# A scan on three engines: GpSimd's product tied to VectorE's scan, a residual moved over a chunk's end, one table set for ScalarE

## The chip, the cores and the metric

The kernel runs on one core of a Trainium2 chip. The metric is the device time of one execution in microseconds (us). Before the change, three timed runs took 5510.24, 5513.22 and 5516.79 us; the median is 5513.22 us. A profiled execution, read below, took 5513.36 us.

The engines are TensorE (PE in the rows; PEld is its weight load), VectorE (DVE), ScalarE (ACT) and GpSimd (POOL); SyncE (SP) issues the transfers. They share the on-chip memory SBUF; PSUM, the accumulator memory, is reached by all but GpSimd here.

## What is computed

A tower of four transformer-like layers over 32 images of 65 tokens, 1024 wide. Each layer is h = h + attn(layernorm(h)), then h = h + ffn(layernorm(h)). The change concerns mostly the "attention" of layer 2, a selective state-space scan, here cut to what matters:

```python
xp = jnp.einsum('bld,rd->blr', x, x_proj_w)          # dt_in (32), B (16), C (16)
dt = jax.nn.softplus(jnp.einsum('blr,dr->bld', dt_in, dt_proj_w) + dt_proj_b)
dA = jnp.exp(dt[..., None] * A)                      # A = -exp(A_log), 1024 x 16
dBx = dt[..., None] * B[:, :, None, :] * x[..., None]
def step(h, inp):
    h = dA_t * h + dBx_t
    y = jnp.einsum('bdn,bn->bd', h, C_t)
y = jnp.moveaxis(ys, 0, 1) + D * x
```

Around it stand a softmax attention (layer 0), a routed feed-forward with top-2 experts (layer 0), a binding attention (layer 1), a routed feed-forward (layer 1), a feed-forward with a Fourier term (layer 2), a grouped softmax attention (layer 3) and a feed-forward with low-rank mixtures (layer 3).

## The kernel before

The tokens are cut in NC = 8 chunks of 4 images (260 columns), held in SBUF with the 1024 features as 8 tiles of 128 partitions. Each stage is a loop over the 8 chunks; in every stage the layer norm of the next chunk is computed beside the current chunk's work. Every engine has its own program, written out by hand; the engines meet at semaphores, and a helper class `Steps` counts an engine's finished operations in a stage, so that `V.at("hc3_1", c)` is the count at which VectorE has finished that operation of chunk c, and `V.prev` the same of the chunk before.

The scan stage (the block from L1515) works in 32 units per chunk, one for each feature tile m (0 to 7) and each quarter q (0 to 3) of the 16 states; a unit is 128 partitions by 4 states by 260 columns (1040). Unit i passes through four engines:

- GpSimd multiplies dt*x by B into one of four SBUF buffers (`bx`, L1532). It waits until TensorE has read the unit that used the buffer four units earlier.
- ScalarE writes exp(dt*A) to PSUM, four instructions for the four states (`da`, L1587), when the scan two units earlier is done.
- VectorE runs the recurrence (`scan`, L1553): one operand in PSUM, the other in the SBUF buffer. Then it multiplies the buffer by C in place (`hc`, L1560); there both operands are in SBUF.
- TensorE adds the four states into one PSUM bank by multiplying with the identity (`y`, L1624, eight instructions a unit). A tile begins with the product of the skip weight D (L1621).

When all four quarters of a tile are summed, VectorE adds the bank to the residual stream: for tiles 0 to 6 behind the first scan of the next tile (`res`, L1557), for tile 7 at the end of the chunk, ahead of the next chunk (L1571). TensorE can begin the next tile only after that. VectorE also does parts of the next chunk's layer norm: the subtraction of the mean behind unit 3 (L262), three short steps and a product behind unit 11 (L271, L274, L277, L285), and the softplus ends and the product dt*x behind units 29 and 30 (L1443, L1449). TensorE sums for the mean and the variance behind units 0 and 6 (L311). VectorE's loop runs over pairs of chunks, so it goes back three times.

A layer norm takes the root by ln and exp on ScalarE (L294, L297), followed by VectorE's three steps (L271 to L277). ScalarE loads a table set before a function that the current set lacks; in the program before, each such load was placed automatically, ahead of L294, L297, L1438 and L1587.

## Time and profile before

| what | value |
|---|---|
| timed runs | 5510.24, 5513.22, 5516.79 us |
| profiled execution, span | 5513.36 us, 5511.6 us |
| busy: TensorE, VectorE, ScalarE, GpSimd | 4203.3, 3674.6, 1594.4, 1312.7 us |
| mean granted TensorE clock | 0.786 of 2.4 GHz |
| table loads at L294, at L297, at L1587, at L1438 | 65, 65, 12, 9; 1283 ns each |

The span is the time from the first to the last instruction; the profiled execution took 1.8 us more. Busy time is summed over the whole program, whose stages have different limits, so the table alone does not say what the end waits for: the page's slices show VectorE at 9 tenths or more only about the middle of the program, where the scan stage lies, and TensorE near that in most other stages. In the rows below, times are in us unless marked ns; a row of a timeline gives the start, the duration, the engine, the line and the operation, and in brackets how long the engine was idle before it and what ended that.

### The profile page before, as it was taken

The numbers are of one execution on the slowest core, as the hardware profiler recorded it, in microseconds if no ns is written. First come the engines' busy times: TensorE is split into PE (matmuls) and PEld (weight loads), VectorE is DVE, ScalarE is ACT, GpSimd is POOL, SyncE is SP. The second block draws the span as 40 slices with busy tenths as digits, with TensorE's granted clock in tenths as the row PEclk, the third lists the DMA queues.
The fourth block names the chain that finished last, engine by engine and source line by source line (L and its number), as shares of the span: only waits on it lengthen the run. The fifth ranks groups of instructions, "written<-read, shape, count | busy, mean of one in ns | idle before, by whom it ended". The sixth has DMA issues, their size and how long they took to land. (4 is left out here: it accounts for less than half of the span.)

```text
span 5511.6 us, 86241 instructions
## 1 busy us (share of the span) xinstructions
PE 4203.3 (76%) x34114; PEld 3293.0 (60%) x34114; DVE 3674.6 (67%) x3471; ACT 1594.4 (29%) x2746; POOL 1312.7 (24%) x678
## 2 busy tenths in 40 slices
PE   0289898888979766665777667666988888886888
PEld 0267776666768665653444444443767677775777
DVE  8855455455456667667999999997666665565544
ACT  1532222232221122223444443443122322232010
POOL 2232223233210000003554554552001121111000
PEclk9678887778879855667777887877997666776999
DMA  0400000000200000001000000001010000001000
GB/s 23 192 9 25 25 25 21 21 9 25 109 17 0 0 0 0 8 0 50 16 32 31 31 32 31 32 0 67 0 46 1 1 2 1 1 1 66 24 15 23
DMA packets 18173, 139.57 MB, mean 25 GB/s; under 512 B 3772, under 2 KB 4424, under 8 KB 6504
## 3 DMA queue, kind: packets, MB, share of 16 engines
q1 hardware_dynamic: 17896, 135.48, 6.4%
q8 instruction: 222, 3.64, 0.3%
q14 instruction: 55, 0.45, 0.0%
HBM read 109.65 MB, written 24.76 MB: 24 GB/s over the span
## 5 line engine op out<-in xcount | busy, mean ns | idle before, releaser
L325 PE MATMUL banks<-arena 128*128 128x260 bf16 x4864 | 1364.5, 281 | 168.6 <-DVE arena L379 102.5
L326 PE MATMUL banks<-arena 128*128 128x260 bf16 x4864 | 1355.6, 279 | 0.0
L327 PE MATMUL banks<-arena 128*128 128x260 bf16 x4864 | 1354.7, 279 | 0.0
L1624 PE MATMUL banks<-arena 128*128 128x260 f32 x2048 | 681.9, 494 | 320.8 <-DVE arena L1560 319.9
L1532 POOL TENSOR_TENSOR arena<-arena 128x1040 f32<-128x1040 f32 x256 | 664.6, 2613 | 907.2 <-PE banks L1624 498.4
L1624 PEld LDWEIGHTS banks<-arena 128*128 128x128 f32 x2048 | 478.4, 244 | 514.9 <-DVE arena L1560 415.8
L325 PEld LDWEIGHTS banks<-arena 128*128 128x128 bf16 x4864 | 478.3, 98 | 290.6 <-issue 153.0
L1553 DVE TENSOR_TENSOR_SCAN arena<-banks,arena 128x1040 f32<-128x1040 f32 x256 | 592.0, 2313 | 11.4 <-issue 7.9
L1587 ACT ACTIVATE banks<-arena 128x256 f32<-128x256 f32 x1024 | 426.3, 463 | 454.8 <-DVE arena L1553 454.7
L326 PEld LDWEIGHTS banks<-arena 128*128 128x128 bf16 x4864 | 484.9, 100 | 112.0 <-issue 0.9
L327 PEld LDWEIGHTS banks<-arena 128*128 128x128 bf16 x4864 | 477.4, 98 | 85.2
L1560 DVE TENSOR_TENSOR arena<-arena 128x1040 f32<-128x1040 f32 x256 | 515.6, 2014 | 8.8
L647 POOL TENSOR_TENSOR arena<-arena 128x260 f32<-128x260 f32 x208 | 144.2, 693 | 1328.3 <-DVE arena L640 487.6
L750 PE MATMUL banks<-arena 65*65 65x65 f32 x2048 | 326.0, 327 | 94.1 <-POOL arena L686 94.1
L739 PE MATMUL banks<-arena 65*32 65x65 f32 x4096 | 359.6, 315 | 46.1 <-ACT arena L710 18.8
L686 POOL TENSOR_TENSOR arena<-arena 65x1040 f32<-65x1040 f32 x128 | 273.0, 2132 | 381.4 <-DVE arena L677 381.4
L750 PEld LDWEIGHTS banks<-arena 65*65 65x65 f32 x2048 | 253.9, 223 | 152.8 <-issue 54.6
L710 ACT ACTIVATE arena<-banks 65x260 f32<-65x260 f32 x512 | 195.1, 384 | 468.7 <-PE banks L750 463.5
L739 PEld LDWEIGHTS banks<-arena 65*32 65x32 f32 x4096 | 251.5, 154 | 115.4 <-ACT arena L710 28.5
L629 DVE TENSOR_TENSOR arena<-banks,arena 128x260 f32<-128x260 f32 x208 | 88.7, 427 | 294.0 <-PE banks L655 293.4
L913 ACT ACTIVATE arena<-banks,arena 128x260 f32<-128x260 f32 x192 | 91.6, 477 | 639.9 <-PE banks L327 639.9
L262 DVE TENSOR_TENSOR arena<-arena,banks 128x2080 f32<-128x2080 f32 x65 | 150.5, 2316 | 133.5 <-PE banks L302 133.5
(227 smaller groups left out, 5679.6 us busy)
## 6 DMA issues: line engine op xcount, KB each, us to landing
arena<-bc_scratch SPq DMA_DIRECT2D x8, 4160.0 KB, 13.7
arena<-h_scratch SPq DMA_DIRECT2D x16, 1040.0 KB, 4.9
arena<-in_qkv_w SPq DMA_DIRECT2D x12, 1024.0 KB, 4.9
h_scratch<-arena SPq DMA_DIRECT2D x1, 8320.0 KB, 22.4
out_h<-arena SPq DMA_DIRECT2D x8, 1040.0 KB, 3.9
arena<-in_base_w SPq DMA_DIRECT2D x8, 1024.0 KB, 9.1
h_scratch<-arena SPq DMA_DIRECT2D x7, 1040.0 KB, 4.6
arena<-h_scratch SPq DMA_DIRECT2D x1, 7280.0 KB, 21.1
```

The costliest lines, as they stand in the source:

```text
L325: pe.matmul(out, w_of(k, 0), x_of(k, 0), start=first and k == 0, stop=False)
L326: pe.matmul(out, w_of(k, 0), x_of(k, 1), start=False, stop=False)
L327: mm = pe.matmul(out, w_of(k, 1), x_of(k, 0), start=False, stop=last and k == kts - 1)
L686: gp.tensor_tensor(s_buf[g % SB], s_buf[g % SB], heads16(rsum[g % SB]), ALU.mult).then_inc(G.done(f"norm{g}"), 1)
L710: a.activation(pt_buf[u % 2], PS[0:S, 5 + u % 2, 0:QT * S], ACT.Copy).then_inc(AC.done(f"pt{g}_{u}"), 1)
L739: mm = pe.matmul(out_of(u, j), v_of(u, j), pt_buf[u % 2][:, j * S:(j + 1) * S], start=True, stop=True)
L750: mm = pe.transpose(PS[0:S, 5 + u % 2, j * S:(j + 1) * S], s_buf[g % SB][:, j, u, :], const("ident", S)[:, 0:S])
L1532: g.tensor_tensor(st[i % ST], ux[:, m, :].unsqueeze(1).broadcast_to([P, UN, CT]), words(BC_AT + slot * BC_W + q * UW, UN, CT), ALU.mult).t ...
L1553: v.tensor_tensor_scan(st_flat[i % ST], da_flat[i % 2], st_flat[i % ST], 0.0, ALU.mult, ALU.add).then_inc(V.done(f"scan{m}_{q}"), 1)
L1560: v.tensor_tensor(st_flat[i % ST], st_flat[i % ST], words(BC_AT + slot * BC_W + SSM * CT + q * UW, UW), ALU.mult).then_inc(V.done(f"hc{m}_ ...
L1587: ins = a.activation(da[i % 2][:, k, :, 1:], x, ACT.Exp, scale=neg_a[:, m, q * UN + k:q * UN + k + 1])
L1624: mm = pe.matmul(y_ps, ident, st[i % ST][:, k, :], start=False, stop=q == NU - 1 and k == UN - 1)
```

## The change

Three edits. First, GpSimd's product of unit i also waits until VectorE has finished `hc` of unit i-2. Second, tile 7's residual of a chunk is taken behind the first scan of the next chunk (named `before` there); chunk 0 adds a bank that is set to zero in the setup, and the last chunk's residual stands after the loop with a semaphore of its own. Third, nine ScalarE programs begin by naming the table set that holds exp and ln together, and the automatic loads inside them are gone.

```diff
@@ nine ScalarE programs, among them the scan's
             def _(a):
+                a.preload_act_table_set("natural_log_exp_and_others")
@@ scan setup, VectorE
+                v.memset(y_ps, 0.0).then_inc(V.done("none"), 1)
@@ scan, the order of VectorE's steps
-                 [f"scan{m}_{q}"] + ([f"res{m - 1}"] if q == 0 and m else []) + [f"hc{m}_{q}"]] + [f"res{KT - 1}"])
+                 [f"scan{m}_{q}"] + ([f"res{m - 1}" if m else "before"] if q == 0 else []) + [f"hc{m}_{q}"]])
+        YV.layer(["last"], 1)
@@ scan, GpSimd
                         g.wait_ge(PE.sem, (PE.at if i >= ST else PE.prev)(f"y{mm_}_{qq_}", c))
+                        mm_, qq_ = units[i - 2]
+                        g.wait_ge(V.sem, (V.at if i >= 2 else V.prev)(f"hc{mm_}_{qq_}", c))
                         g.tensor_tensor(st[i % ST], ux[:, m, :].unsqueeze(1).broadcast_to([P, UN, CT]),
...
@@ scan, VectorE
-                            if q == 0 and m:
-                                v.wait_ge(PE.sem, PE.at(f"y{m - 1}_{NU - 1}", c))
-                                v.tensor_tensor(h_tile(c, m - 1), y_ps, h_tile(c, m - 1), ALU.add
-                                                ).then_inc(V.done(f"res{m - 1}"), 1)
+                            if q == 0:
+                                if m:
+                                    v.wait_ge(PE.sem, PE.at(f"y{m - 1}_{NU - 1}", c))
+                                    tile = h_tile(c, m - 1)
+                                else:
+                                    v.wait_ge(PE.sem, PE.prev(f"y{KT - 1}_{NU - 1}", c))
+                                    tile = h_tile(v.snap((c + NC - 1) & (NC - 1)), KT - 1)
+                                v.tensor_tensor(tile, y_ps, tile, ALU.add
+                                                ).then_inc(V.done(f"res{m - 1}" if m else "before"), 1)
...
-                        v.wait_ge(PE.sem, PE.at(f"y{KT - 1}_{NU - 1}", c))
-                        v.tensor_tensor(h_tile(c, KT - 1), y_ps, h_tile(c, KT - 1), ALU.add
-                                        ).then_inc(V.done(f"res{KT - 1}"), 1)
+                v.wait_ge(PE.sem, PE.at(f"y{KT - 1}_{NU - 1}", NC - 1))
+                v.tensor_tensor(h_tile(NC - 1, KT - 1), y_ps, h_tile(NC - 1, KT - 1), ALU.add
+                                ).then_inc(YV.done("last"), 1)
@@ scan, TensorE
-                                    pe.wait_ge(V.sem, V.prev(f"res{KT - 1}", c))
+                                    pe.wait_ge(V.sem, V.at("before", c))
```

GpSimd's program at the start of a chunk of the scan, before. The product is the TENSOR_TENSOR; `tensor_steps` counts TensorE, `vector_steps` VectorE.

```order
L1528 ISA [waits bc_loaded]
L1531 ISA [waits scan_input_vector_steps]
L1532 TENSOR_TENSOR arena<-arena 128x1040 [waits tensor_steps]
L1531 REGISTER_ALU
L1532 TENSOR_TENSOR arena<-arena 128x1040 [waits tensor_steps]
```

The same place in the changed program.

```order
L1535 ISA [waits bc_loaded]
L1538 ISA [waits scan_input_vector_steps]
L1540 ISA [waits tensor_steps]
L1541 TENSOR_TENSOR arena<-arena 128x1040 [waits vector_steps]
L1538 REGISTER_ALU
L1540 REGISTER_ALU [waits tensor_steps]
L1541 TENSOR_TENSOR arena<-arena 128x1040 [waits vector_steps]
```

The wait on TensorE has moved to an instruction ahead of the product, and the product itself waits for VectorE.

VectorE's program around the end of a pair's first chunk, before: u = dt*x (L1449), scan (L1553, printed as SCALAR_TENSOR_TENSOR), hc (L1560), the residual of tile 7 (L1571), and the next chunk's first scan and hc.

```order
L1449 TENSOR_TENSOR arena<-arena 128x2080
L1552 REGISTER_ALU
L1553 SCALAR_TENSOR_TENSOR arena<-banks,arena 128x1040
L384 REGISTER_ALU
L1560 TENSOR_TENSOR arena<-arena 128x1040
L1570 REGISTER_ALU
L1571 ISA
L1571 TENSOR_TENSOR arena<-banks,arena 128x260
L1549 ISA
L1552 REGISTER_ALU
L1553 SCALAR_TENSOR_TENSOR arena<-banks,arena 128x1040
```

The same place in the changed program (u is L1453, scan L1562, the residual L1571, hc L1574).

```order
L1453 TENSOR_TENSOR arena<-arena 128x2080
L1561 REGISTER_ALU
L1562 SCALAR_TENSOR_TENSOR arena<-banks,arena 128x1040
L384 REGISTER_ALU
L1574 TENSOR_TENSOR arena<-arena 128x1040
L1558 ISA
L1561 REGISTER_ALU
L1562 SCALAR_TENSOR_TENSOR arena<-banks,arena 128x1040
L1569 REGISTER_ALU
L1571 REGISTER_ALU x2
L1571 ISA
L1571 TENSOR_TENSOR arena<-banks,arena 128x260
```

The next chunk's scan now stands ahead of the residual, with three register operations for the tile's address behind it.

ScalarE's program at the end of a chunk of the binding attention (layer 1), before: ln at L294, exp at L297.

```order
L293 ISA
L294 ACT_TABLE_LOAD
L294 ACTIVATE arena<-banks,arena 128x260
L295 ISA
L297 ACT_TABLE_LOAD
L297 ACTIVATE arena<-arena 128x260
L1310 REGISTER_ALU
```

The same place in the changed program; a load stands once at the head of the block instead (L1312).

```order
L293 ISA
L294 ACTIVATE arena<-banks,arena 128x260
L295 ISA
L297 ACTIVATE arena<-arena 128x260
L1313 REGISTER_ALU
```

Both loads are gone from the loop.

## Rows read from the trace of the kernel before

**Rows 1.** Groups of instructions by line, scan stage: busy, mean ns | idle before, releasers.

```profile
L1532 POOL TENSOR_TENSOR arena<-arena 128x1040 f32<-128x1040 f32 x256 | 664.6, 2613 | 907.2 <-PE banks L1624 498.4 <-POOLq L1465 319.0 <-DVE arena L1449 89.3
L1560 DVE TENSOR_TENSOR arena<-arena 128x1040 f32<-128x1040 f32 x256 | 515.6, 2014 | 8.8
L1587 ACT ACTIVATE banks<-arena 128x256 f32<-128x256 f32 x1024 | 426.3, 463 | 454.8 <-DVE arena L1553 454.7
L1557 DVE TENSOR_TENSOR arena<-banks,arena 128x260 f32 x56 | 23.6, 421 | 19.4 <-PE banks L1624 19.4
L277 DVE SCALAR_TENSOR_TENSOR arena<-arena 128x260 f32<-128x260 f32 x8 | 9.6, 1203 | 0.3
L274 DVE SCALAR_TENSOR_TENSOR arena<-arena 128x260 f32<-128x260 f32 x8 | 8.6, 1081 | 0.3
L1571 DVE TENSOR_TENSOR arena<-banks,arena 128x260 f32 x8 | 3.4, 429 | 25.7 <-PE banks L1624 25.7
```

**Rows 2.** One line's instructions (hc, product, scan): duration ns min/median/max, first and last start.

```profile
L1560 DVE TENSOR_TENSOR arena<-arena x256: 1242/1592/3446, 2541.6 to 3804.0; 128x1040 f32<-128x1040 f32 x128
...
L1532 POOL TENSOR_TENSOR arena<-arena x256: 2375/2392/3412, 2536.4 to 3786.7; 128x1040 f32<-128x1040 f32 x128
...
L1553 DVE TENSOR_TENSOR_SCAN arena<-banks,arena x256: 2306/2311/2324, 2539.3 to 3801.6; 128x1040 f32<-128x1040 f32 x128
...
  issue: 7.9, 3
```

**Rows 3.** Timeline of VectorE, three hc inside a chunk.

```profile
2901.86 1.68 DVE L1560 TENSOR_TENSOR arena<-arena 128x1040 f32<-128x1040 f32 x1
...
2905.80 3.42 DVE L1560 TENSOR_TENSOR arena<-arena 128x1040 f32<-128x1040 f32 x1
...
2915.44 1.24 DVE L1560 TENSOR_TENSOR arena<-arena 128x1040 f32<-128x1040 f32 x1
```

**Rows 4.** Timeline of GpSimd, the same stretch.

```profile
2900.05 2.39 POOL L1532 TENSOR_TENSOR arena<-arena 128x1040 f32<-128x1040 f32 x1 [5.07 <-PE banks L1624]
2902.96 5.17 POOL L1532 TENSOR_TENSOR arena<-arena 128x1040 f32<-128x1040 f32 x2 [0.52 <-PE banks L1624]
2912.89 2.38 POOL L1532 TENSOR_TENSOR arena<-arena 128x1040 f32<-128x1040 f32 x1 [4.77 <-PE banks L1624]
```

**Rows 5.** Timeline of VectorE at the end of the first chunk.

```profile
2685.07 2.32 DVE L1553 TENSOR_TENSOR_SCAN arena<-banks,arena 128x1040 f32<-128x1040 f32 x1
2687.42 1.38 DVE L1560 TENSOR_TENSOR arena<-arena 128x1040 f32<-128x1040 f32 x1
```

**Rows 6.** Timeline of GpSimd at the same place.

```profile
2685.32 10.42 POOL L1532 TENSOR_TENSOR arena<-arena 128x1040 f32<-128x1040 f32 x4 [12.76 <-DVE arena L1449]
```

**Rows 7.** Timeline of TensorE in the scan: a sum for the norm, two units.

```profile
2725.32 3.67 PE L311 MATMUL banks<-arena 128*128 128x260 f32 x16
...
2742.13 2.03 PE L1624 MATMUL banks<-arena 128*128 128x260 f32 x8 [1.79 <-DVE arena L1560]
...
2929.21 3.65 PE L1624 MATMUL banks<-arena 128*128 128x260 f32 x8 [1.87 <-DVE arena L1560]
```

**Rows 8.** Timeline of ScalarE, end of a chunk of the binding attention.

```profile
2037.24 1.28 ACT L297 ACT_TABLE_LOAD   x1
2038.53 0.42 ACT L297 ACTIVATE arena<-arena 128x260 f32<-128x260 f32 x1
```

**Rows 9.** Timeline of VectorE, the same place.

```profile
2038.98 0.43 DVE L271 SCALAR_TENSOR_TENSOR arena<-banks,arena 128x260 f32<-128x260 f32 x1 [3.56 <-ACT arena L297]
```

**Rows 10.** Waits, binding attention (1920 to 2280): who for whom, us, times, longest.

```profile
DVE arena L271 <- ACT arena L297: 28.5, 8, 3.6
```

**Rows 11.** Timeline of ScalarE, end of the scan's setup.

```profile
2527.83 1.28 ACT L1438 ACT_TABLE_LOAD   x1
```

**Rows 12.** Waits, feed-forward of layer 2 (3850 to 4115).

```profile
DVE arena L271 <- ACT arena L297: 18.3, 8, 2.3
```

**Rows 13.** Busy times by stretch, that feed-forward: us, each engine's busy (count), clock, DMA.

```profile
3850.00:4115.00 265.00, 253.25 (x1810) 181.13 (x1808) 165.04 (x138) 51.03 (x51) 0.00 (x0) 0.98 0.03 13
```

More of the change, by code:

```diff
@@ L1124, in _ @@
                 def _(a):
+                    a.preload_act_table_set("natural_log_exp_and_others")
                     if base:
@@ L1309, in _ @@
             def _(a):
+                a.preload_act_table_set("natural_log_exp_and_others")
                 with a.Fori(0, NC) as c:
@@ L1399, in build @@
         XV = Steps(sem("scan_input_vector_steps"))
+        YV = Steps(sem("scan_last_residual_steps"))
         ln_open(LN_BY_TENSOR)
@@ L1461, in spread @@
                          ).then_inc(bc_in, 16)
-        V.layer(["neg", "zero0", "zero1"] + [f"diag{m}" for m in range(KT)], 1)
+        V.layer(["neg", "zero0", "zero1", "none"] + [f"diag{m}" for m in range(KT)], 1)
         AC.layer(["a"], 1)
@@ L1474, in _ @@
             def _(a):
+                a.preload_act_table_set("natural_log_exp_and_others")
                 a.wait_ge(w_in[4], 48)
@@ L1569, in _ @@
                                 dt_v(v, c + 1, 1 - slot)
-                        v.wait_ge(PE.sem, PE.at(f"y{KT - 1}_{NU - 1}", c))
-                        v.tensor_tensor(h_tile(c, KT - 1), y_ps, h_tile(c, KT - 1), ALU.add
-                                        ).then_inc(V.done(f"res{KT - 1}"), 1)
+                v.wait_ge(PE.sem, PE.at(f"y{KT - 1}_{NU - 1}", NC - 1))
+                v.tensor_tensor(h_tile(NC - 1, KT - 1), y_ps, h_tile(NC - 1, KT - 1), ALU.add
+                                ).then_inc(YV.done("last"), 1)
             @block.scalar
             def _(a):
+                a.preload_act_table_set("natural_log_exp_and_others")
                 with a.Fori(0, NC, 2) as even:
@@ L1637, in _ @@
                                 dt_p(pe, c + 1, i - 16)
-        for t in (V, AC, G, PE, XP, XA, XV):
+        for t in (V, AC, G, PE, XP, XA, XV, YV):
             t.close()
@@ L1700, in _ @@
             def _(a):
+                a.preload_act_table_set("natural_log_exp_and_others")
                 for u, unit in units:
@@ L1735, in _ @@
             def _(a):
+                a.preload_act_table_set("natural_log_exp_and_others")
                 with a.Fori(0, NC, 2) as even:
@@ L1860, in _ @@
             def _(a):
+                a.preload_act_table_set("natural_log_exp_and_others")
                 for u, unit in units:
@@ L2029, in _ @@
             def _(a):
+                a.preload_act_table_set("natural_log_exp_and_others")
                 for u, unit in units:
```

## The prediction

> **What bounds the kernel now.** I read the page first, then the groups by line in the scan stage, then one line's spread of durations, then timelines of VectorE, GpSimd and TensorE over the same microseconds, and last the waits of the stages that use the table loads.
>
> The scan stage is the longest that VectorE sets: its first scan starts at 2539.3, its last at 3801.6, which is 4.95 us for each of 256 units (1262.3 over 255) [rows 2]. Scan and hc hardly wait at all (8.8 us in all ahead of hc [rows 1], 7.9 ahead of the scan in the three loop turns [rows 2]), while GpSimd and ScalarE are idle for 907 and 455 us ahead of their main lines [rows 1].
>
> The reader should see one thing in the spread of durations [rows 2]: the scan takes 2306 to 2324 ns, always the same, but hc takes 1242 to 3446 ns, with a mean of 2014 [rows 1]. The operation is the same 256 times. The timelines of the two engines over the same stretch tell why [rows 3, 4]. At 2900.05 a GpSimd product starts and runs to 2902.44; the hc that starts at 2901.86 takes 1.68 us, 0.44 more than 1.24, that is, until 0.14 before the product's end it got nothing done. At 2902.96 two products run back to back to 2908.13; the hc of 2905.80 ends at 2909.22, which is 1.24 after 2907.98, again about 0.15 before the product's end. The product of 2912.89 is over at 2915.27, and the hc that starts at 2915.44 takes 1.24. So hc stands still while GpSimd multiplies, and the product stretches too (median 2392, up to 3412 ns [rows 2]). The scan, which has one operand in PSUM, runs beside products unharmed. GpSimd starts when TensorE has read the unit four back [rows 4], and about 2 us behind an hc is just where the next hc will be met.
>
> **GpSimd's wait on hc.** The product of unit i now starts when hc of unit i-2 ends, which is when scan i-1 starts. TensorE's wait (unit i-4) is over long before: it is two units, some 7 us, older. The trace already holds this very phase once per chunk. At a chunk's end GpSimd waits for VectorE's L1449, starts 0.25 us behind the start of the scan, and the hc behind that scan takes 1.38 us [rows 5, 6]: 0.14 more than 1.24. I take 1.38.
>
> In 8 of 32 units the residual (0.43) stands between scan and hc, so the product is over and hc costs 1.24. hc after: 256 x 1.24 + 24 x 8 x 0.14 = 317 + 27 = 344 us, against 515.6 [rows 1]. Term: **-171 us**. Bounds: no contention at all gives -198; a start that is later by as much again as the 0.25 seen gives 192 x 0.25 = 48 back, -123.
>
> A unit is then about 3.7 us (2685.07 to 2688.80 [rows 5]). The others fit beside it: a product of 2.39 started 0.25 behind the scan is ready at 2.64, a microsecond ahead of the scan that reads it; ScalarE's four exponentials take 4 x 0.46 = 1.9 at most [rows 1]; TensorE's unit 2.03 at full clock [rows 7].
>
> Two places lose. Behind unit 11 VectorE's L274 (both operands in SBUF) now meets the product that started 0.2 earlier and has to wait some 1.95 us, so L274 and L277 take 2 x 0.43 + 1.95 = 2.8 a chunk. They cost 8.6 + 9.6 = 18.2 now [rows 1], so they are hit already; 8 x 2.8 = 22.5. Term: **+4**. Behind unit 29 L1443 starts ahead of the product, so the product is the one that waits, and it has unit 30 to recover: 0.
>
> **The residual over the chunk's end.** VectorE waits 25.7 us in eight places at L1571 for TensorE's last unit [rows 1], 3.2 each. A scan of 2.31 now fills the first part of it, in seven of the eight: 7 x 2.34 = 16.4. Three of them also lie behind VectorE's loop turn, which costs 7.9 us in three [rows 2] today behind the residual and will then run while TensorE works; that hides the 0.9 or so left over in each, 2.6. Term: **-19**, bounds -16 and -25. The extra residual of chunk 0 and the setup's zeroing cost 0.43 and less: **+0.5**. What is late next is TensorE: the first product of the next tile now waits for a residual that stands one scan later, but it needs that unit's hc anyway, which comes later still.
>
> **Residuals inside a chunk.** With hc shorter, TensorE's unit has less time ahead of the residual: from the end of hc to the end of the next scan there are 2.26 us, and 2.03 plus some 0.06 fit if the clock is full. Behind unit 6 the 3.67 of the variance [rows 7] stands between two units; then unit 7 is late by about 2 us at its residual, 8 x 2 = 16, and I add 8 for units that a slow clock stretches. Together 24 against 19.4 now [rows 1]: **+5**. Bounds: 0 (-19) and every residual at half clock (next part but one).
>
> **The table loads.** They count only where VectorE waits for the exp of a layer norm. In the binding attention it does, 8 times, 28.5 us [rows 10]: ln ends, 1.28 us of table load, exp, then L271 at once [rows 8, 9]. The load in front of ln lies under ScalarE's wait for the variance. So 8 x 1.29 = **-10** us. In layer 2's feed-forward VectorE also waits, 18.3 us [rows 12], but TensorE is busy for 253 of 265 us [rows 13] and does not wait for it: 0, at the most -10. In the scan's setup the load ahead of the last ln is in a serial chain [rows 11]: **-1**. In the other stages the exp is early, and the new load at a block's head runs while ScalarE waits for its first input: 0.
>
> The Trainium skill (ScalarE: Activation LUTs, What ACT_TABLE_LOAD costs) puts a switch of sets at 1283 ns for the load and some 1380 ns of drain, 2.66 us together. The rows show 1.28 and an exp that begins 0.01 later, so no drain is to be seen here; by the page's price the binding attention would give 8 x 2.66 = 21 us, the setup 2.7, and the sum would be 5309 us, an estimate that I do not follow. The same skill (ScalarE activation tables: per-element evaluation and per-set limits) states that the table does not change what an instruction takes; no run shows an exp from the joint set yet.
>
> Sum: -171 + 4 - 19 + 0.5 + 5 - 10 - 1 = -191.5 on the profiled execution's 5513.4 (span 5511.6 and 1.8 around it): 5321.9. The median of the timed runs lies 0.1 lower: **5322 us**, 3.5% less.
>
> **Rivals.** *TensorE's clock.* A unit takes 2.03 us behind 1.79 of idle and 3.65 behind 1.87 of idle [rows 7]: the granted clock is at the upper of 2.4 and 1.2 GHz in the first and mostly at the lower in the second. After the change TensorE idles some 1.6 us in every unit. If it falls to the lower level there, each of 60 residuals inside the loop waits 3.65 + 0.06 - 2.26 = 1.45: 87 us in place of the 24 + 4 reckoned with, 5322 + 59 = 5381 us. For it: a mean clock of 0.79 today. Against: the idle gaps today are often over 3 us, these are short and regular, and a unit of 3.65 would leave no idle at all.
>
> *The stall is not GpSimd's, or the wait does not move the product.* If hc is slow for another reason, or TensorE's wait still ends last, only the other edits act: 5513.4 - 19 + 0.5 - 11 = 5484 us. For it: a wait of two semaphores is only put down to the last. Against: both stalls [rows 3, 4] end 0.14 to 0.15 ahead of a product's end, and the hc without a product is free.
>
> *Slower: the product loses its gap.* GpSimd gives up its lead of up to three units. If the product reaches memory later than the next hc, more than 2.26 us behind the hc that releases it, it must wait for that hc too, and the scan then waits for the whole product: a unit costs 2.31 + 1.24 + 2.39 + 0.16 - 0.08 = 6.02 us where scan and hc cost 2.31 + 2.01 - 0.08 = 4.24 now. 256 x 1.78 = 456 us more, less 30: 5939 us. It decides at a delay of 2.26 us between the signal and the product; the trace shows 0.25 [rows 5, 6].
>
> **Chances and range.** Forecast 0.75; clock 0.13; only the other edits 0.06; nothing acts 0.02; lost gap 0.04. What this kernel's times can tell from no change is 0.2%, 11 us. Faster 0.94, within 0.2% 0.02, slower 0.04. The forecast's own bounds: no contention and no residual waits give 5322 - 27 - 24 = 5271; a start 0.25 later gives 5370; with the clock case the upper end is about 5400. I take 5275 to 5400.
>
> **What would show it.** Right: hc with a median near 1380 ns and a mean near 1350, hardly any over 2000; products of 2390, none over 2700 except behind unit 29; idle at the product given to VectorE's hc; scan starts some 3.7 us apart; no idle worth naming at the scan for GpSimd; no residual ahead of a chunk's first scan; L271 waiting 2.3 in place of 3.6 in the binding attention. Wrong: idle ahead of the scan released by GpSimd (lost gap), idle of 1.4 us at most L1571 residuals (clock), or an hc mean still near 2000. If hc falls as said but the time does not, the waits have moved to TensorE, and the residual's row has them.

## The result and the profile after

| | kernel before | changed kernel |
|---|---|---|
| median of the timed runs, us (lowest to highest) | 5511.73 (5507.01 to 5516.79) | 5266.09 (5261.76 to 5274.56) |
| ratio to before, 95% interval | | 0.9556 (0.9539 to 0.9573) |
| profiled execution, span, us | 5513.36, 5511.6 | 5274.56, 5272.8 |
| busy, us: TensorE, VectorE, ScalarE, GpSimd | 4203.3, 3674.6, 1594.4, 1312.7 | 4048.3, 3496.2, 1407.8, 1276.5 |
| mean granted TensorE clock | 0.786 | 0.817 |

The change saves 246 us, 4.4%; beside the runs of the experiments below (e5, e15) it saves 234 and 232. A fourth timed run of the kernel before, 5507.01 us, stands in its median here. The forecast was 5322 us, with a range of 5275 to 5400: the sign was right, the time came out 9 us under the lower end. The stages below are read from the first and last start of one line in each; they give most of the difference in the span, 238.8 us.

| stretch, us | before | after | difference | forecast |
|---|---|---|---|---|
| binding attention (its residuals) | 309.2 | 297.1 | -12.1 | -10 |
| scan stage (first to last scan) | 1262.3 | 1056.4 | -205.9 | -180.5 |
| feed-forward of layer 2 | 243.3 | 243.2 | 0 | 0 |
| attention of layer 3 | 835.4 | 819.3 | -16.1 | 0 |
| feed-forward of layer 3 | 417.6 | 414.3 | -3.3 | 0 |

What is left lies in the gaps between the stages. The feed-forward of layer 3 takes 412.6 to 417.6 us in the runs below, with its loads (e2 412.6, e8 417.5) and without (e1 414.4, e11 417.6), so its 3.3 us are not put down to the change. The attention of layer 3 spreads too, 829.5 to 835.4 us in the runs with its loads in their place and 812.2 to 819.3 in those without (e13 and e14, which add a delay, aside): the difference is there in all of them, but its size is known to a few us only.

The groups of the scan stage, changed kernel, answer to [rows 1]; the columns are as there.

```profile
L1541 POOL TENSOR_TENSOR arena<-arena 128x1040 f32<-128x1040 f32 x256 | 629.1, 2458 | 742.5 <-DVE arena L1574 396.7 <-POOLq L1469 315.9 <-DVE arena L1453 26.3
L1574 DVE TENSOR_TENSOR arena<-arena 128x1040 f32<-128x1040 f32 x256 | 330.8, 1292 | 8.8
L1571 DVE TENSOR_TENSOR arena<-banks,arena 128x260 f32 x64 | 26.9, 421 | 19.4 <-PE banks L1639 19.1 <-issue 0.3
L274 DVE SCALAR_TENSOR_TENSOR arena<-arena 128x260 f32<-128x260 f32 x8 | 19.2, 2399 | 0.3
L277 DVE SCALAR_TENSOR_TENSOR arena<-arena 128x260 f32<-128x260 f32 x8 | 3.4, 430 | 0.3
L1585 DVE TENSOR_TENSOR arena<-banks,arena 128x260 f32<-128x260 f32 x1 | 0.4, 428 | 3.9 <-PE banks L1639 3.9
```

GpSimd's product (L1541) now waits for VectorE's hc (L1574) where it waited for TensorE. The hc fell from 515.6 to 330.8 us, the residuals' waits from 19.4 + 25.7 to 19.1 + 3.9. L274 takes 2399 ns: it now always meets a product. The spread of single durations, which answers to [rows 2]:

```profile
L1574 DVE TENSOR_TENSOR arena<-arena x256: 1242/1301/1464, 2530.0 to 3586.2; 128x1040 f32<-128x1040 f32 x128
...
L1541 POOL TENSOR_TENSOR arena<-arena x256: 2377/2394/4393, 2524.8 to 3576.0; 128x1040 f32<-128x1040 f32 x128
...
L1562 DVE TENSOR_TENSOR_SCAN arena<-banks,arena x256: 2307/2310/2325, 2527.4 to 3583.8; 128x1040 f32<-128x1040 f32 x128
```

No hc takes over 1464 ns, where the longest took 3446. Three timelines of one stretch answer to [rows 3, 4, 7]: VectorE, GpSimd, TensorE, changed kernel.

```profile
2700.12 2.31 DVE L1562 TENSOR_TENSOR_SCAN arena<-banks,arena 128x1040 f32<-128x1040 f32 x1
2702.47 1.30 DVE L1574 TENSOR_TENSOR arena<-arena 128x1040 f32<-128x1040 f32 x1
2703.69 2.31 DVE L1562 TENSOR_TENSOR_SCAN arena<-banks,arena 128x1040 f32<-128x1040 f32 x1
```

```profile
2700.28 2.39 POOL L1541 TENSOR_TENSOR arena<-arena 128x1040 f32<-128x1040 f32 x1 [1.18 <-DVE arena L1574]
2703.85 2.39 POOL L1541 TENSOR_TENSOR arena<-arena 128x1040 f32<-128x1040 f32 x1 [1.18 <-DVE arena L1574]
```

```profile
2700.26 2.03 PE L1639 MATMUL banks<-arena 128*128 128x260 f32 x8 [1.54 <-DVE arena L1574]
2703.82 2.03 PE L1639 MATMUL banks<-arena 128*128 128x260 f32 x8 [1.54 <-DVE arena L1574]
```

Each product starts 0.16 us behind a scan (2700.28 to 2700.12) and is over 0.20 behind the start of the hc. A unit without a residual or a norm step takes 3.57 us (2700.12 to 2703.69); the mean over all units is 4.14 (1056.4 over 255) where it was 4.95. TensorE idles 1.54 ahead of this unit and still takes 2.03 for it, the shorter of the two durations of [rows 7], at the upper clock. Of the units that TensorE's timeline shows whole, 173 of 202 take at most 2.1 us, where 75 of 153 did before; its granted clock over the scan stage, by the busy times per stretch, went from 0.79 to 0.92.

### The profile page after: what moved, and what is told of

Read it like the earlier page. It is cut to its first block and busy times, and to the rows that moved or that the text cites. A ratio compares the mean times of both kernels' runs of the same rounds, so it can differ in the third digit from the quotient of the medians.

```text
span 5272.8 us, 86374 instructions
## 1 busy us (share of the span) xinstructions
PE 4048.3 (77%) x34114; PEld 3194.6 (61%) x34114; DVE 3496.2 (66%) x3473; ACT 1407.8 (27%) x2605; POOL 1276.5 (24%) x678
## 5 line engine op out<-in xcount | busy, mean ns | idle before, releaser
L1541 POOL TENSOR_TENSOR arena<-arena 128x1040 f32<-128x1040 f32 x256 | 629.1, 2458 | 742.5 <-DVE arena L1574 396.7
L1639 PE MATMUL banks<-arena 128*128 128x260 f32 x2048 | 561.4, 422 | 229.8 <-DVE arena L1574 228.9
L1639 PEld LDWEIGHTS banks<-arena 128*128 128x128 f32 x2048 | 400.9, 205 | 388.5 <-DVE arena L1574 324.8
L1562 DVE TENSOR_TENSOR_SCAN arena<-banks,arena 128x1040 f32<-128x1040 f32 x256 | 591.8, 2312 | 8.5 <-issue 5.3
L1574 DVE TENSOR_TENSOR arena<-arena 128x1040 f32<-128x1040 f32 x256 | 330.8, 1292 | 8.8
```

The costliest lines, as they stand in the source:

```text
L1541: g.tensor_tensor(st[i % ST], ux[:, m, :].unsqueeze(1).broadcast_to([P, UN, CT]), words(BC_AT + slot * BC_W + q * UW, UN, CT), ALU.mult).t ...
L1562: v.tensor_tensor_scan(st_flat[i % ST], da_flat[i % 2], st_flat[i % ST], 0.0, ALU.mult, ALU.add).then_inc(V.done(f"scan{m}_{q}"), 1)
L1574: v.tensor_tensor(st_flat[i % ST], st_flat[i % ST], words(BC_AT + slot * BC_W + SSM * CT + q * UW, UW), ALU.mult).then_inc(V.done(f"hc{m}_ ...
L1639: mm = pe.matmul(y_ps, ident, st[i % ST][:, k, :], start=False, stop=q == NU - 1 and k == UN - 1)
```

## The experiments

Edits are to the kernel before, unless the text says that they are to the changed kernel. The runs fall into four groups, e1 to e4, e5 to e8, e9 to e12 and e13 to e16, each on one chip, with runs of the kernel before beside them, whose medians lay between 5499.98 and 5503.05 us. Total times and ratios are compared within a group; lengths of stages and durations also from one group to another.

### The three edits, each alone

The tables alone: the same line at the head of nine ScalarE programs.

```diff
             def _(a):
+                a.preload_act_table_set("natural_log_exp_and_others")
```

> The kernel before with the nine table sets named, nothing else. Theory A (the two loads of each layer norm lie on a chain of their own wherever ScalarE has work queued behind them): the stages gain what the changed kernel's stages gained outside the scan, about 12 us ahead of the scan, 16 in the attention of layer 3 and 3.5 in each of the two feed-forwards around it, some 33 us in all, near 5479 us; the attention of layer 3 (first to last row of VectorE's residual line) falls from 835 to about 819 us. Rival B (the 16 us of layer 3 come from the scan's edits, by the clock that TensorE carries on, or by chance): only 12 to 17 us, near 5497 us, and layer 3's attention stays at 835.

Measured: 5466.93 us, ratio 0.9925 (0.9902 to 0.9947), 36 us less. The forecast gave this edit 11 us; the binding attention falls by 12.1, the way from its last residual to the first scan, where the setup's load lies, by 1.1, and the attention of layer 3 by 19.1, to 816.3 us. Of the rest, 3.2 us lie in layer 3's feed-forward, which spreads by as much for no known cause.

GpSimd's wait alone:

```diff
+                        mm_, qq_ = units[i - 2]
+                        g.wait_ge(V.sem, (V.at if i >= 2 else V.prev)(f"hc{mm_}_{qq_}", c))
```

> The kernel before with only GpSimd's wait on hc of unit i-2. Theory A: hc falls from 2014 to about 1290 ns on average, 185 us, the short norm steps lose 4, and the waits for the residual hardly change: near 5330 us. Rival B (the wait gains only with the residual moved, since the stop at a chunk's end breaks the phase): hc stays above 1500 ns, over 5390 us.

Measured: 5324.96 us, ratio 0.9677 (0.9656 to 0.9698). The hc is 330.7 us, as in the changed kernel, so this wait alone brings the whole of that fall. The residuals wait 16.2 inside the chunks and 29.2 at their ends.

The residual behind the next chunk's scan alone:

```diff
-                            if q == 0 and m:
-                                v.wait_ge(PE.sem, PE.at(f"y{m - 1}_{NU - 1}", c))
+                            if q == 0:
+                                if m:
+                                    v.wait_ge(PE.sem, PE.at(f"y{m - 1}_{NU - 1}", c))
...
+                                else:
+                                    v.wait_ge(PE.sem, PE.prev(f"y{KT - 1}_{NU - 1}", c))
```

> The kernel before with only the last residual moved behind the next chunk's first scan. Theory A (the 23 us of waits at the chunk's end are given back whole): near 5489 us. Rival B (VectorE, freed at the chunk's end, meets GpSimd's products sooner, and hc takes longer by what the residual no longer waits): within 8 us of 5512, with hc's sum above 516 us.

Measured: 5498.14 us, ratio 0.999 (0.9978 to 1.0002): nothing that can be told from zero. Its groups in the scan stage, to be held against [rows 1]:

```profile
L1568 DVE TENSOR_TENSOR arena<-arena 128x1040 f32<-128x1040 f32 x256 | 520.1, 2032 | 8.8
L1565 DVE TENSOR_TENSOR arena<-banks,arena 128x260 f32 x64 | 26.9, 421 | 32.9 <-PE banks L1632 32.8
L277 DVE SCALAR_TENSOR_TENSOR arena<-arena 128x260 f32<-128x260 f32 x8 | 13.7, 1718 | 0.3
L274 DVE SCALAR_TENSOR_TENSOR arena<-arena 128x260 f32<-128x260 f32 x8 | 12.1, 1515 | 0.3
```

The waits fell from 45.1 to 32.8 us and 2.1 at the last residual, a gain of 10.2. But L274 and L277 rose from 18.2 to 25.8 and hc by 4.5, since they now met the products in another phase, that is, at another moment of their run. What was won was given back. With GpSimd's wait beside it the phase is fixed:

> The changed kernel without the nine named table sets (the automatic loads stand again). Theory A: the scan stage is that of the changed kernel, some 205 us shorter than before, the other stages are those of before: near 5300 us, layer 3's attention 835 us. Rival B: layer 3's attention 819 us here too, near 5280 us.

Both scan edits without the tables: 5300.45 us, ratio 0.9634 (0.9612 to 0.9656). From the wait alone to both, the scan stage goes from 1081.1 to 1060.2 us: the residual's edit is worth 21 us there.

The changed kernel once more, as a base for the runs of edits to it:

> The changed kernel once more, as the measure for the two kernels that vary it, on the same chip and beside the same runs of the kernel before: 0.956 of the time before, about 240 us less.

Measured: 5268.97 us, ratio 0.9576 (0.9563 to 0.9588).

### What the hc collides with

GpSimd's product is released half a unit later, just as hc begins (changed kernel):

```diff
-                        mm_, qq_ = units[i - 2]
-                        g.wait_ge(V.sem, (V.at if i >= 2 else V.prev)(f"hc{mm_}_{qq_}", c))
+                        mm_, qq_ = units[i - 1]
+                        g.wait_ge(V.sem, (V.at if i >= 1 else V.prev)(f"scan{mm_}_{qq_}", c))
```

> The changed kernel, but GpSimd's product of unit i waits for the scan of unit i-1 instead of the hc of unit i-2, so that it is released just when hc i-1 begins. Theory A (GpSimd's product and VectorE's hc, both with two operands in SBUF, exclude each other; the scan with an operand in PSUM is free): one of the two stands still until the other is done, and scan i needs the product, so a unit costs 2.31 + 1.24 + 2.39 and some 0.05 = 6.0 us where it costs 3.65 in the changed kernel: hc of 1.24 with products of 3.5, or products of 2.39 with hc of 3.4. Scan stage about 1500 to 1540 us, total about 5710 to 5750: slower than before. Rival B (they share the memory, each slowed by a part): the product takes 2.39 plus at most half of hc, a unit about 2.31 + 0.16 + 2.9 = 5.4, total about 5700 at most and rather 5600. Rival C (no conflict, hc was slow for another reason): a unit is 2.31 + 0.16 + 2.39 = 4.9, hc stays 1.24 and the product 2.39, total about 5580.

Measured: 5777.66 us (one run), the scan stage 1569.5 us. Slower than before by 277 us with the same work. VectorE and GpSimd at one place of it:

```profile
2710.63 1.24 DVE L1574 TENSOR_TENSOR arena<-arena 128x1040 f32<-128x1040 f32 x1
2714.35 2.33 DVE L1453 TENSOR_TENSOR arena<-arena 128x2080 f32<-128x2080 f32 x1 [2.48 <-POOL arena L1541]
```

```profile
2710.68 3.44 POOL L1541 TENSOR_TENSOR arena<-arena 128x1040 f32<-128x1040 f32 x1 [4.49 <-DVE arena L1562]
```

The hc started 0.05 earlier, so it took its 1.24, and the product took 3.44 in place of 2.39: it lost 1.05 of the 1.19 us that the hc still had to run, so it was let in 0.14 before the hc's end. The median product of this run is 3445 ns. The total is 28 us above the upper end that theory A gave; the durations are those of exclusion, as in A, and not of sharing.

Then the product cut to 4 of 260 columns of each state (kernel before; the scan reads the words of B in its place, so this part of the computation is left out):

```diff
-                        g.tensor_tensor(st[i % ST], ux[:, m, :].unsqueeze(1).broadcast_to([P, UN, CT]),
-                                        words(BC_AT + slot * BC_W + q * UW, UN, CT), ALU.mult
+                        g.tensor_tensor(st[i % ST][:, :, 0:4], ux[:, m, 0:4].unsqueeze(1).broadcast_to([P, UN, 4]),
+                                        words(BC_AT + slot * BC_W + q * UW, UN, CT)[:, :, 0:4], ALU.mult
```

> The kernel before, with GpSimd's product cut to 4 of 260 columns of each state, and the scan reading the words of B in the product's place: GpSimd's share of the work is left out, all waits and the order stay. Theory A (hc is stretched by GpSimd's product alone): hc 1242 to about 1250 ns in all 256, 318 us in all against 515.6, L274 and L277 at 430 ns; the scan stage falls by 195 to 215 us to some 1050 to 1065. Rival B (hc is stretched by TensorE's or ScalarE's work, or by its own place): hc stays near 2000 ns and the total near 5503.

Measured: 5292.72 us (one run), scan stage 1054.7 us. All 256 hc take 1242 to 1245 ns:

```profile
L1561 DVE TENSOR_TENSOR arena<-arena x256: 1242/1243/1245, 2538.5 to 3593.2; 128x1040 f32<-128x1040 f32 x128
```

With the product all but gone, hc is never stretched, though TensorE, ScalarE and all waits are as before. The two runs show from both sides that hc and product exclude each other, while the scan, with one operand in PSUM, takes 2306 to 2325 ns in all of these kernels. The Trainium skill (SBUF — State Buffer, SBUF: two separate sides) calls the port pair that VectorE and GpSimd share an exclusive lock, held for a whole instruction by the one that starts first; in this case's rows the loser was let in 0.14 us before the winner's recorded end, and otherwise as the Trainium skill says.

### How the phase sets the rest of the stretch

The two waits in the other order (changed kernel), so that the wait for hc stands on an instruction ahead of the product, and the product itself waits for TensorE:

```diff
-                        mm_, qq_ = units[i - ST]
-                        g.wait_ge(PE.sem, (PE.at if i >= ST else PE.prev)(f"y{mm_}_{qq_}", c))
                         mm_, qq_ = units[i - 2]
                         g.wait_ge(V.sem, (V.at if i >= 2 else V.prev)(f"hc{mm_}_{qq_}", c))
+                        mm_, qq_ = units[i - ST]
+                        g.wait_ge(PE.sem, (PE.at if i >= ST else PE.prev)(f"y{mm_}_{qq_}", c))
```

> The changed kernel with GpSimd's two waits in the other order, so that the product itself waits for TensorE and an instruction ahead of it for VectorE's hc, as the last product of a chunk's end was held in the kernel before. Theory A (hc loses 0.06 us instead of the 0.14 reckoned with because the product itself holds the wait, and is then released 0.08 sooner): products start some 0.25 us behind the scan instead of 0.16, hc rises from 1292 to about 1350 ns on average, and the time by 192 x 0.08 = 15 us over the changed kernel. Rival B (the 0.14 belonged to that place, not to the kind of wait): hc stays at 1292 ns and the time within 5 us of the changed kernel's.

Measured: 5284.3 us, ratio 0.9608 (0.9596 to 0.9621), 15 us more than the changed kernel beside it (5268.97). VectorE, then GpSimd:

```profile
2703.48 2.31 DVE L1562 TENSOR_TENSOR_SCAN arena<-banks,arena 128x1040 f32<-128x1040 f32 x1
2705.82 1.38 DVE L1574 TENSOR_TENSOR arena<-arena 128x1040 f32<-128x1040 f32 x1
```

```profile
2703.71 2.39 POOL L1541 TENSOR_TENSOR arena<-arena 128x1040 f32<-128x1040 f32 x1 [1.25 <-DVE arena L1574]
```

The product starts 0.23 behind the scan, 0.07 later than in the changed kernel, and the hc takes 1.38, 0.08 more; all 256 take 344.5 us together. This is the value that the forecast had read from the chunk's end, where the wait also stands on an instruction ahead of the product.

### Where the norm steps stand

L274 loses 2 us a chunk to the product. First the norm's steps ahead of the hc of unit 11 (changed kernel), which ends behind the product:

```diff
+                            if i == 11:
+                                ln_v4(v, n, small_ps)
+                                ln_v5(v, n, x=xnb[1 - slot], dst=xnb[1 - slot])
                             own(v, V, c)
...
-                            if i == 11:
-                                ln_v4(v, n, small_ps)
-                                ln_v5(v, n, x=xnb[1 - slot], dst=xnb[1 - slot])
```

> The changed kernel with the layer norm's steps of unit 11 (three short ones and the product) between scan and hc of that unit instead of behind hc. Theory A (the short step waits 1.96 us a chunk for the product that the hc just ahead of it released; between scan and hc no product runs): the step falls from 2399 to about 430 ns, 8 x 1.96 = 16 us less than the changed kernel. Rival B (hc of unit 11 comes 3.7 us later, TensorE gets its unit later and starts it at the lower clock, and VectorE waits at the next residual instead): 5 us less or nothing, with more than 25 us of waits at the residuals.

Measured: 5264.46 us, ratio 0.9573 (0.956 to 0.9585), which can't be told from the changed kernel. L274 did fall to 430 ns, but the residuals' waits rose from 21.9 to 33.4 us: the late hc of unit 11 starts TensorE's unit late, after 4.97 of idle and at 3.65 us, and the residual of that tile waits for it one unit later. TensorE, then VectorE:

```profile
2709.52 3.65 PE L1639 MATMUL banks<-arena 128*128 128x260 f32 x8 [4.97 <-DVE arena L1577]
```

```profile
2713.32 0.43 DVE L1571 TENSOR_TENSOR arena<-banks,arena 128x260 f32 x1 [1.62 <-PE banks L1639]
```

Then the same steps behind the residual of unit 12, `if i == 12` in the place above. There the residual's 0.43 us lets the product end, and three units lie ahead of the next residual.

> The changed kernel, with the three short norm steps and their product (L271 to L285) moved from behind the hc of unit 11 to between the residual and the hc of unit 12. The residual's 0.43 us lets GpSimd's product end first, so L274 should fall from 2399 to about 430 ns, 16 us in all. Theory A (what ate this gain when the steps stood ahead of the hc of unit 11 was that a residual followed one unit later; here three units of TensorE with some 1.6 us of slack each lie ahead of the next residual): residual waits stay near 20 us, and the time is about 16 below the changed kernel, near 5253. Rival B (a late hc costs TensorE its time whatever follows): the waits at the next residual rise by about as much, and the time stays at 5264 to 5269.

Measured: 5259.03 us, ratio 0.9561 (0.9546 to 0.9577). Once more, with the changed kernel beside it:

> The changed kernel once more, for the comparison with the next run on the same chip: 5266 to 5270.

> The norm steps behind the residual of unit 12, once more. Theory A (three units with slack take up the late hc): 8 to 12 us below the changed kernel of the same call, near 5258. Rival B (the 11 us less in the scan stage of the profiled run were chance): level with the changed kernel within its interval.

Measured: 5267.9 us (5264.34 to 5275.68) for the changed kernel, ratio 0.9585 (0.9566 to 0.9603), and 5256.99 us (5251.24 to 5260.65) for the other, ratio 0.9562 (0.9543 to 0.958). The two sets of runs do not touch; the version is some 11 us faster than the changed kernel and the fastest here. Its VectorE at the place:

```profile
2707.67 0.43 DVE L1571 TENSOR_TENSOR arena<-banks,arena 128x260 f32 x1
2708.01 0.42 DVE L271 SCALAR_TENSOR_TENSOR arena<-banks,arena 128x260 f32<-128x260 f32 x1
2708.46 0.43 DVE L274 SCALAR_TENSOR_TENSOR arena<-arena 128x260 f32<-128x260 f32 x1
```

L274 saves 8 x 1.97 = 15.8 us; the residuals' waits, 25.3 where the changed kernel beside it has 21.8, take 3.5 back.

### Where the tables' 36 us come from

The load of one set in layer 3's attention alone (the line of the first edit, once):

> The kernel before with the table set named in the attention of layer 3 alone. Theory A (both loads stand in ScalarE's queue ahead of the first exponential of the attention, which waits for nothing else): that stage falls from about 834 to 817 us, and the whole by 17 us. Rival B (only the 1.05 us by which that exponential starts late is given back, and the rest of the 17 us came with the other stages' shift): 8 to 9 us.

Measured: 5479.85 us, ratio 0.9963 (0.995 to 0.9976), 23 us less; the stage falls from 835.4 to 816.3 us. ScalarE and VectorE of the kernel before, at the start of a chunk's softmax (L1875 copies v, L294 and L297 are the next chunk's norm, L694 the first exponential, L671 the subtraction ahead of it, L675 the sum behind it):

```profile
4391.86 1.02 ACT L1875 ACTIVATE arena<-banks 65x1024 f32<-65x1024 f32 x1 [3.65 <-PE banks L1910]
4392.90 1.28 ACT L294 ACT_TABLE_LOAD   x1
4394.20 0.48 ACT L294 ACTIVATE arena<-banks,arena 128x260 f32<-128x260 f32 x1
4394.69 1.28 ACT L297 ACT_TABLE_LOAD   x1
4395.99 0.42 ACT L297 ACTIVATE arena<-arena 128x260 f32<-128x260 f32 x1
4396.31 1.05 ACT L694 ACTIVATE arena<-arena 65x1040 f32<-65x1040 f32 x1
```

```profile
4394.02 1.24 DVE L671 TENSOR_TENSOR arena<-banks,arena 65x1040 f32<-65x1040 f32 x1
4397.40 1.23 DVE L675 TENSOR_REDUCE arena<-arena 65x16 f32<-65x1040 f32 x1 [2.14 <-ACT arena L694]
```

The same place with the tables' edit alone:

```profile
4370.93 0.47 ACT L294 ACTIVATE arena<-banks,arena 128x260 f32<-128x260 f32 x1
4371.43 0.42 ACT L297 ACTIVATE arena<-arena 128x260 f32<-128x260 f32 x1
4373.16 1.07 ACT L694 ACTIVATE arena<-arena 65x1040 f32<-65x1040 f32 x1 [1.31 <-DVE arena L671]
```

Before, the subtraction is done at 4395.26, but the exponential starts at 4396.31: it is queued behind the two loads. Without them ScalarE waits for VectorE instead, and the sum's wait is 1.14 in place of 2.14. VectorE does not wait for the norm's own exp here, so that wait shows no cost. That explains 8 us, of 16 in the changed kernel and 19 here. The rest is TensorE's: with the same 8141 matmuls it is busy for 11.2 us less, before and with the tables' edit alone (the stage's length, then the busy time of TensorE first, its granted clock third from the end):

```profile
4185.00:5020.00 835.00, 727.52 (x8141) 606.91 (x8139) 493.64 (x653) 238.98 (x439) 168.06 (x132) 0.66 0.01 1
```

```profile
4167.00:4983.00 816.00, 716.33 (x8141) 599.45 (x8142) 494.08 (x655) 220.33 (x425) 168.10 (x132) 0.67 0.01 2
```

Is it the queue, or the loads? The kernel before with all its loads, and the norm behind the first exponential:

```diff
-                    ln_a2(a, n)
                     for g in range(GROUPS + LAG):
                         probs_a(a, c, g, False)
+                        if g == 0:
+                            ln_a2(a, n)
```

> The kernel before with all its table loads; only in the attention of layer 3 the norm's ln and exp, with the two loads ahead of them, stand behind the first exponential of the softmax on ScalarE instead of ahead of it. Theory A (the loads cost there because the first exponential is queued behind them): VectorE's wait for the first exponential falls from 2.14 to about 1.14, 8 us in eight chunks; if TensorE's upper clock at the end of the projections comes with it, 16. Layer 3's attention 835 to 827 or 818, total 5495 or 5486. Rival B (the loads cost by themselves, wherever they stand in the queue): that stage stays at 833 to 836 and the total near 5503.

Measured: 5488.35 us, ratio 0.9976 (0.9966 to 0.9986), 12 us less; the stage takes 818.9 us, 16.5 of the 19.1 us, with every load kept. ScalarE, then VectorE, at the start of a softmax:

```profile
4381.06 1.07 ACT L694 ACTIVATE arena<-arena 65x1040 f32<-65x1040 f32 x1 [2.13 <-DVE arena L671]
4382.15 1.28 ACT L294 ACT_TABLE_LOAD   x1
```

```profile
4382.16 1.23 DVE L675 TENSOR_REDUCE arena<-arena 65x16 f32<-65x1040 f32 x1 [1.14 <-ACT arena L694]
```

The sum's wait is 1.14 here too. So it is the place of the loads in the queue. Then the opposite, the tables' edit with ScalarE's copy L1875 done three times (e13), or three times and a half (e14), and no load:

```diff
+                    a.activation(v7.rearrange("p (n b) w -> p n (b w)", n=2), PS[0:S, 5:7, :], ACT.Copy
+                                 ).then_inc(AC.done("pad0"), 1)
+                    own(a, AC, c)
...
                     a.activation(v7.rearrange("p (n b) w -> p n (b w)", n=2), PS[0:S, 5:7, :], ACT.Copy
                                  ).then_inc(AC.done("vt0"), 1)
```

> Only the tables edit, as in the run of that alone (layer 3's attention 816.3 us there), with the copy of 65x1024 at L1875 done three times instead of once on ScalarE: no table load, but 2 x 1.02 and some 0.1 each between for the first exponential to wait, of which 1.31 was idle anyway, so VectorE's wait is about 0.9 longer in each chunk. Theory A (TensorE's lower clock at this place follows from the delay itself): the stage loses 8 x 0.9 = 7 for the wait and about 8 by the clock, 829 to 833, and the transposes L1918 take near 400 ns. Rival B (the lower clock had to do with the loads or the order of the queue): only the wait, about 823, transposes near 285 ns.

> The same with half a copy more (65x512, some 0.55 with its gap): VectorE's wait some 1.5 longer than in the tables edit alone. Theory A: 816 + 12 + 8, about 834 to 838, transposes near 400 ns. Rival B: 828, transposes near 285 ns. If the clock hangs on where the stretch falls in time and not on the size of the delay, the transposes may differ from those of the other run either way.

Measured (one run each): 5478.58 and 5488.03 us; the stage takes 825.3 and 832.9 us. Groups of that stage, VectorE's sum and TensorE's transposes ahead of the softmax: the tables alone, then e13, then e14, then the kernel before (in a view that ends ahead of its last sum; with it the wait is 99.9 us).

```profile
L675 DVE TENSOR_REDUCE arena<-arena 65x16 f32<-65x1040 f32 x64 | 78.8, 1232 | 92.0 <-ACT arena L694 92.0
L1918 PE MATMUL banks<-arena 128*65 128x128 f32 x64 | 9.0, 284 | 15.6 <-DVE arena L640 15.6
```

```profile
L675 DVE TENSOR_REDUCE arena<-arena 65x16 f32<-65x1040 f32 x64 | 78.8, 1232 | 96.1 <-ACT arena L694 96.1
L1924 PE MATMUL banks<-arena 128*65 128x128 f32 x64 | 11.2, 332 | 15.6 <-DVE arena L640 15.6
```

```profile
L675 DVE TENSOR_REDUCE arena<-arena 65x16 f32<-65x1040 f32 x64 | 78.8, 1232 | 100.7 <-ACT arena L694 100.7
L1927 PE MATMUL banks<-arena 128*65 128x128 f32 x64 | 13.0, 370 | 15.5 <-DVE arena L640 15.5
```

```profile
L675 DVE TENSOR_REDUCE arena<-arena 65x16 f32<-65x1040 f32 x63 | 77.6, 1232 | 97.2 <-ACT arena L694 97.2
L1910 PE MATMUL banks<-arena 128*65 128x128 f32 x64 | 14.2, 397 | 15.6 <-DVE arena L640 15.6
```

The wait grows by 4.1 and 8.7 us, the stage by 9.0 and 16.6: about two for one, though the delay of e13 was half of what had been expected. TensorE's busy time in the stage goes from 716.3 to 722.0 and 726.0 us, the transposes from 284 to 332 and 370 ns, towards the 727.5 us and 397 ns of before. No table is loaded in these loops, so TensorE's lower clock here comes with the delay itself. Its size is rough: four other runs with the loads in their place (e2, e3, e4, e10) have one and the same wait, 100.5 to 101.0 us, but transposes of 317 to 348 ns and a stage of 829.5 to 833.2 us. By what TensorE's clock falls, as the delay grows, no run shows.

## Why the prediction missed

**The mechanism and the sign held.** That hc stands still while GpSimd multiplies was read from [rows 2 to 4]; a product moved onto hc (e9) and a product taken away (e10) show it. The lost gap did not come: a product is ready 1.02 us ahead of the scan that reads it (2700.28 + 2.39 to 2703.69). The clock's rival did not come either: the regular unit stayed at 2.03 with 1.54 of idle. "Only the other edits act" is out by e2.

**The hc term, -171, was mis-sized: -184.8.** The step took 1.38 from the chunk's end [rows 5, 6] for every unit. There the wait is on an instruction ahead of the product; in the changed kernel the product carries it, starts 0.16 behind the scan, and hc takes 1.30. e6 puts the wait where the forecast's row had it and measures 1.38, in sum 344.5 us against the forecast's 344. The order rows ahead of the prediction showed which instruction carries which wait, and the step did not use it. 14 us.

**L274 and L277, +4:** 18.2 to 22.6 us, +4.4. Behind unit 29 the product was the one that waited, 4.39 us, without cost to the scan, as written.

**The chunk's end, -19 and +0.5:** 25.7 us of waits became 3.7 at the first residuals of chunks, 0.3 of issue and 3.9 at the last; the loop turns went from 7.9 to 5.3. With the extra residual's 0.4 that is about -20. The term held for the changed kernel, but not as a term by itself: alone the edit gave nothing (e3).

**Residuals inside a chunk, +5, was wrong in sign: -4** (-2.4 and -2.6 in e5 and e15, the changed kernel again). The 8 waits behind the variance measure 1.68 to 1.70 each, 13.5 in all against 16 reckoned. The 8 us for units at a slow clock measure 1.9, in four places (3.4 and 3.3 in e5 and e15): 29 of 202 units took longer than 2.1 us. 9 us.

**The table loads, -11, was the step that failed in kind.** The binding attention gave its part: L271's waits fell from 28.5 [rows 10] to 18.3.

```profile
DVE arena L271 <- ACT arena L297: 18.3, 8, 2.3
```

The setup gave its 1 us (from the last residual of the binding attention to the first scan, 273.2 before, 272.0 after). An exp from the joint set takes what it took: 420 ns at L297 and 463 in the scan, before and after. Layer 2's feed-forward went as said as well: there L271's waits fell from 18.3 [rows 12] to 8.0 and the stage kept its 243 us, TensorE being the bound. The 2.66 us a switch that the forecast quoted from the Trainium skill (ScalarE: Activation LUTs, What ACT_TABLE_LOAD costs) would have given an estimated 21 us in the binding attention; the waits show 10.2, the load alone. But the sentence "they count only where VectorE waits for the exp of a layer norm" left out what is queued behind the loads on ScalarE. In layer 3's attention that is the first exponential of the softmax, on VectorE's path; 8 us by the wait, 8 more by TensorE's clock. 16 us. Of the terms given with bounds this one alone left them: -11, at the most -21, where the tables' edit measures -36 in all (e1), 32 of them in the three places named there.

Of the 47 us that the span fell by beyond the sum, hc has 14, the residuals about 10, layer 3's attention 16 and the binding attention 1 to 2. The remaining 5 or so lie in layer 3's feed-forward and in gaps between stages, and are not explained; the timed median lies 8 us below the profiled execution as well. The range, too, was drawn without the loads: its lower end let hc and the residuals' waits fall, down to 5271, was then set at 5275, and held the loads at 11 us.

## What to carry to other kernels

Where operations of two engines exclude each other, as hc and product do here, start the one as soon as the other engine begins an operation that does not collide, and put that wait on the instruction that works, not on one ahead of it: here 0.07 us a unit, 15 us in all. When an instruction is removed from a queue, look at who waits for each instruction queued behind it, and not only at who waits for its own result. A step that is moved off a collision must not stand where a residual soon waits for what it delays: unit 11 gave nothing, unit 12 gave 11 us.

## What was not expected of the hardware

- A product whose own wait was last started 0.16 us behind the scan; with the wait on an instruction ahead of it, 0.23 (e6).
- An hc or L274 that meets a product was let in about 0.14 us before the product's end, and a product that met an hc likewise (3.44 where 2.39 + 1.19 would be 3.58).
- Short idle ahead of TensorE's units, over 3 us in 9 of 188 places where it waits for hc, went with a mean granted clock of 0.92 in the scan stage; before, with over 3 us in 37 of 158 such places, it was 0.79.
- A wait of VectorE's that was 0.5 us longer in each chunk of layer 3's attention cost about twice its length (e13, one run); the other half came with TensorE at a lower clock.
